# Bias attention: the first half of the value projection in the third step instead of the fourth

### What is the reference?

```python
x = x + rope_attention(layernorm(x))        # 16 heads of 8
x = x + ffn(layernorm(x))
x = x + bias_attention(layernorm(x))        # 16 heads of 64
x = x + ffn(layernorm(x))

def bias_attention(x, Wq, Wk, Wv, Wo, bo, rel_pos_bias):
    q, k, v = (split_heads(x @ W) for W in (Wq, Wk, Wv))   # (B, 16, T, 64)
    logits = einsum('bhqd,bhkd->bhqk', q, k)
    logits = logits + causal + pos_bias(rel_pos_bias, T)   # causal: -inf above the diagonal
    probs = softmax(logits / 64)
    out = einsum('bhqk,bhkd->bhqd', probs, v)
    return merge_heads(out) @ Wo + bo
```

### Which lines change?

Job 4, the value projection of the next pair for its first 512 tokens, is done in step 2 instead of step 3. Step 2 had no job; its job stands behind the group of sums over all eight key blocks (32 matmuls) and ahead of the step's five chunks. Step 3 keeps the first output job and job 3. The eviction of job 4 stays with ScalarE and moves with it. Three quantities follow: the place of the items in the ring, the bank of those between the two places, and the item that each waits for. With A for an item that ScalarE evicts and V for VectorE, steps 2 and 3 were `c0A c1V c2A c3V c4V | OUTV 3A 4A c0A c1V c2A c3V c4A c5V` and are `4A c0A c1V c2A c3V c4V | OUTV 3A c0A c1V c2A c3V c4A c5V`.

```diff
 OLD_SUMS_AT = {0: 2, 1: 3}
 JOBS = 6
 OUT = JOBS
-JOBS_AT = [(1,), (2,), (), (OUT, 3, 4), (0, 5, OUT + 1)]
+JOBS_AT = [(1,), (2,), (4,), (OUT, 3), (0, 5, OUT + 1)]
 EXPS_FIRST = [2, 1, 3, 2, 0]
 FIRST_JOB, LAST_JOB = 1, 5
```

### Where does the old version spend its time?

How to read it: one execution, slowest core, us unless ns; L and a number is a source line. 1 busy time by engine, 2 the same in 40 slices (tenths; PEclk the granted TensorE clock), 3 DMA queues, 4 the chain that set the end, 5 groups by cost and what they waited for, 6 DMA issues and landing times.

```text
span 1811.0 us, 35612 instructions
## 1 busy us (share of the span) xinstructions
PE 1730.9 (96%) x12121; PEld 962.6 (53%) x12121; DVE 1220.2 (67%) x2981; ACT 1103.6 (61%) x2591; POOL 637.2 (35%) x983
## 2 busy tenths in 40 slices
PE   6799999999989899999999999999999999999898
PEld 3333333333336566666666666666666666666555
DVE  6888888888737566666666666666666666666654
ACT  5448888888863465665665665656566565566422
POOL 7613322332246333333333333333333333333311
PEclk9779999999999999999999999999999999999999
DMA  4501111111111100000000000000000000000011
GB/s 127 161 2 47 40 35 44 47 40 33 28 39 47 40 11 13 24 13 12 25 13 12 25 13 13 24 13 13 24 13 13 24 13 13 24 13 12 20 41 42
DMA packets 57153, 54.64 MB, mean 30 GB/s; under 512 B 7570, under 2 KB 50354, under 8 KB 56982
## 3 DMA queue, kind: packets, MB, share of 16 engines
q1 hardware_dynamic: 56566, 51.18, 9.9%
q10 hardware_dynamic: 416, 1.25, 0.2%
HBM read 36.84 MB, written 11.56 MB: 27 GB/s over the span
## 4 chain that ended last, share of the span: by engine, by line
PE 72%; ACT 14%; issue 6%; POOL 4%; DVE 4%; DMA 0%; DVEq 0%; POOLq 0%
PE ps L1728 13%; PE ps L1719 12%; PE ps L1756 10%; ACT room L1564 8%; PE ps L832 7%; PE ps L1697 5%; PE ps L794 4%; PE ps L816 4%; PE ps L1708 3%; PE ps L1701 3%; ACT probs L696 2%; PE ps L792 2%; PE ps L1263 1%; PE ps L1270 1%; PE ps L1274 1%
## 5 line engine op out<-in xcount | busy, mean ns | idle before, releaser
L1530 POOL TENSOR_SCALAR room<-room,b_rden 128x256 f32<-128x256 f32 (+7 forms) x512 | 376.5, 749 | 720.1 <-DVE b_rden L1618 720.1
L1564 ACT ACTIVATE room<-room,b_neg_max 128x256 f32<-128x256 f32 (+7 forms) x512 | 394.0, 772 | 247.0 <-DVE b_neg_max L1611 247.0
L1611 DVE CUSTOM_DVE_ANT_0 room<-ps,band 128x256 f32<-128x256 f32 (+7 forms) x512 | 359.8, 754 | 151.6 <-PE ps L1719 106.3
L734 DVE TENSOR_REDUCE row_max<-ps 128x1 f32<-128x512 f32 (+2 forms) x576 | 357.2, 682 | 47.9 <-PE ps L794 45.4
L696 ACT ACTIVATE probs<-ps 128x512 f32<-128x512 f32 (+3 forms) x768 | 316.9, 507 | 54.1 <-PE ps L816 46.3
L1728 PE MATMUL ps<-identf,room 128*128 128x128 f32 x2304 | 316.0, 280 | 11.7 <-ACT pair_qk L1554 2.1
L1728 PEld LDWEIGHTS ps<-identf,room 128*128 128x128 f32 x2304 | 252.8, 141 | 108.9 <-issue 56.6
L1719 PE MATMUL ps<-pair_qk 64*128 64x512 f32 (+3 forms) x1536 | 292.9, 507 | 2.8 <-DVE b_neg_max L1611 2.8
L1628 DVE COPY probsT<-ps 128x256 f32<-128x256 f32 (+2 forms) x256 | 137.0, 540 | 106.1 <-PE ps L1728 106.1
L794 PE MATMUL ps<-stack 64*128 64x128 bf16 (+2 forms) x1280 | 178.7, 274 | 8.3 <-issue 6.8
L1719 PEld LDWEIGHTS ps<-pair_qk 64*128 64x128 f32 x1536 | 130.3, 187 | 101.1 <-issue 87.8
(11 more groups left out here) (176 smaller groups left out, 1945.7 us busy)
## 6 DMA issues: line engine op xcount, KB each, us to landing
band<-bias_rows_dram SPq DMA_DIRECT2D x64, 128.0 KB, 2.1
stack<-qk_parts_dram SPq DMA_DIRECT2D x64, 96.0 KB
qk_parts_dram<-room SPq DMA_DIRECT2D x6, 768.0 KB, 5.1
stack<-qk_parts_dram SPq DMA_DIRECT2D x64, 64.0 KB
bias_rows_dram<-bias_rows_once_dram SPq DMA_DIRECT2D x16, 192.0 KB, 3.8
w_pair<-L_attn_b_Wq SPq DMA_DIRECT2D x33, 64.0 KB, 1.9
w_pair<-L_attn_b_Wk SPq DMA_DIRECT2D x33, 64.0 KB, 2.0
w_pair<-L_attn_b_Wv SPq DMA_DIRECT2D x33, 64.0 KB, 2.0
```

What stands on the lines that cost most here:

```text
L734: dve.reduce_max(dst, src, AX.X).then_inc(p1_max, 1)
L1530: pool.tensor_scalar(p, p, rden[:, slot, k, h:h + 1], 1.0, ALU.mult, ALU.mult).then_inc(norm_done, 1)
L1564: act.activation(p, p, ACT.Exp, bias=mneg[:, slot, k, h:h + 1], scale=-1.0, accum_out=den[:, slot, k, h:h + 1]).then_inc(exp_done, 1)
L1611: dve.tensor_tensor_reduce(out=sc[slot][:, h, lo:lo + w], in0=psS[h][:, lo:lo + w], in1=band[par][:, h, T - w:T], scale=1.0, scalar=-LOW, ...
```

### What were the times without the change?

| | |
|---|---|
| median of the runs | 1814.77 us |
| profiled execution | 1812.8 us, span 1811.0 us |
| mean granted TensorE clock | 0.984 |
| TensorE busy | 1730.9 us, 96% |
| TensorE weight loads | 962.6 us, 53% |
| VectorE busy | 1220.2 us, 67% |
| ScalarE busy | 1103.6 us, 61% |
| GpSimd busy | 637.2 us, 35% |
| transposes of the probabilities (L1728), matmuls | 316.0 us, 2304 |
| chain that ended last, share of TensorE | 72% |

### What was predicted before the run?

The prediction took TensorE to bound the bias attention, so only its stalls count. New waits in step 2 and job 4's weight load, with nothing freed in step 3, summed to about +0.2 us times 31, +6 us: 1,820 us, range 1,811 to 1,827.

### Did it help?

The kernel needs nearly the same time, 0.2% more.

The changed kernel takes 1816.55 us (median of 20 runs, 1816.23 to 1818.81); the kernel before took 1812.93 us (20 runs, 1812.33 to 1815.74) beside it. The ratio is 1.002, with a 95% interval of 1.0014 to 1.0027: slower by 3.6 us, at the edge of the 0.2% from which the prediction counted a change.

What follows compares the result with a forecast made beforehand.

Steps and rivals of the forecast that it cites:

- Only TensorE's own stalls can move the time: Bias attention: TensorE is the bound, busy 1,082.99 of 1,100 us, and the change removes no work.
- Step 3 keeps its stall: Step 3: the move frees nothing, as the third chunk then waits for ScalarE's copy of job 3, ending just as late.
- The stalls of step 3: Step 3 before the change: 16 transposes took 2.50 us against 2.09 us in step 1, so stalls cost 0.41 us.
- A new wait of 0.24 us for the job's copy in step 2: Step 2, third chunk: 0.24 us of idle weight loads behind six transposes, some 0.10 to 0.15 us reaching the matmuls.
- The fourth chunk waits a further 0.05 us for the first chunk's copy: Step 2: the first chunk's copy now stands behind job 4's on ScalarE, an estimated 0.05 us wait.
- nearly free of waits: Step 2 before the change: its transposes take 2.19 us, only 0.10 us above the undisturbed group.
- the sum of +0.2 us a pair: All terms of steps 2 and 3 together: about +0.2 us a pair, times 31, +6 us.
- Job 4 after the sums may show its first weight load: Step 2, job 4 behind the large group of sums: its first weight load may show, up to 0.1 us.
- The way to a faster kernel: Step 3 loses its stall, step 2 hides the new one: 0.3 us times 31, 1,806 us; faster by over 0.2%: 0.14.

### Why was the prediction right in its direction and too large in its sum?

The kernel became 3.6 us slower (1812.93 to 1816.55 us, ratio 1.002, interval 1.0014 to 1.0027). Forecast was 1,820 us from 1814.77 us, a loss of about 6 us, in a range of 1,811 to 1,827 us. The cause of the loss is 0.12 us a pair on TensorE, which is busy for 1,082.72 us of 1,100 us, times 31 pairs: 3.7 us. By the rows of one pair it has two parts. The job's first weight load stands uncovered behind the sums (its first matmul lasts 0.38 us instead of 0.27 us), and the first matmul of the transposes, which now follow the job and not the sums, gives 0.06 us back (0.27 us instead of 0.33 us): 0.05 us. The waits for free PSUM banks in step 2 grew from 0.22 us to 0.29 us: 0.07 us. A kernel with the job in its new place, but with only a quarter of its copy made, parts the two: a pair takes 34.26 us there, against 34.21 us before the change and 34.34 us after it.

- Only TensorE's own stalls can move the time: right. VectorE, ScalarE and GpSimd had part of their work moved by about a microsecond in each pair, and outside job 4 and the transposes of step 2 no group of TensorE changed by more than 0.01 us.
- Step 3 keeps its stall: right. Its transposes took 2.50 us before and after, since their third chunk now waits 0.36 us for the copy of the second key job, in the place of 0.37 us for that of the value job. With three quarters of that value copy left out in the kernel before, 10.1 us were saved (1802.95 us against 1813.09 us), which is what could be had there (9.6 us by the rows, after later waits of the group had changed too) and what the move did not collect. The stalls of step 3 were put at 0.41 us, the difference from step 1. They are 0.60 us before the change: 0.35, 0.05 and 0.20 us before the sixth, ninth and fourteenth transpose.
- A new wait of 0.24 us for the job's copy in step 2, of which 0.10 to 0.15 us reach the matmuls: the wait came (0.26 us of idle weight loads), and 0.24 us of it reached the matmuls. This term was put too small.
- The fourth chunk waits a further 0.05 us for the first chunk's copy: it does wait 0.05 us, but that is less than the 0.13 us before the change. **Here lies the step that failed: the waits that step 2 already had were left out.** The prediction took step 2 of the kernel before as nearly free of waits, since its transposes took 2.19 us, close to the 2.09 us of step 1. Step 1 has waits of its own (its eighth and twelfth transposes add 0.24 and 0.16 us instead of 0.11 us), so it was no undisturbed measure, and step 2 had 0.13 us before its fourth chunk and 0.09 us before its fifth. The new wait ahead of them took their place: all three bank waits together grew by 0.07 us, not by 0.15 to 0.20 us. Two errors, a new wait put too small and old waits left out, worked against each other: by luck the sum of +0.2 us a pair is nearer to the measured 0.12 us than its account of the waits would have it. With only a quarter of the job's copy made in the changed kernel, the new wait went and both old ones returned, for a gain of 0.07 us a pair (1815.11 us, ratio 1.0009, interval 1.0 to 1.0018).
- Job 4 after the sums may show its first weight load, up to 0.1 us: it shows 0.11 us in the job, and 0.05 us net. With the whole job ahead of the sums, where its copy has 3.39 us of cover, the kernel was slower still, 1819.83 us: there job 4 costs 1.09 us instead of 0.89 us. Directly behind another projection, in step 1, it costs 0.89 us, and the kernel took 1814.12 us, no measurable difference from before.
- The way to a faster kernel, the loss of step 3's stall for a time of 1,806 us, did not come. In the kernels with a full copy the stall stayed with whichever projection stands directly ahead of the chunks.
- The forecast also started 1.8 us too high, from the median of three runs (1814.77 us); the longer series gave 1812.93 us.

A waiting transpose ended 0.38 to 0.39 us after the copy that it waited for. In step 2 after, the job's copy ends at 1058.05 + 0.59 = 1058.64 us and the seventh transpose at 1057.85 + 1.17 = 1059.02 us. In step 2 before, VectorE's copy of the second chunk ended at 1054.03 + 0.56 = 1054.59 us and the thirteenth transpose at 1053.12 + 1.86 = 1054.98 us. This shows which copy each wait hangs on, also where no idle time of the weight loads is shown for it.

The Trainium skill, page "TensorE: Matmul & The Clock Gate", section "LDWEIGHTS (loading the stationary operand)", puts a weight load at its columns divided by 1.2, in ns, which is 107 ns for 128 columns. The trace agrees with it for the pace of the transposes (0.11 us each). What an uncovered load of 128 columns costs here is another matter: it added 0.11 us to the first matmul of the job and 0.05 us to that of the transposes. The records of the two loads differ by as much (0.19 and 0.14 us).

### What carries over to other kernels?

Where a ring of buffers limits a full engine, removing one item from a step lets the item ahead of it take over the same wait, and a new wait early in a group swallows the later ones: add up the waits of the whole group, from the starts of neighbouring groups, and not the new one alone. A neighbouring group is a measure of "undisturbed" only once its single matmuls have been looked at. Of the places tried, the small job was cheapest directly behind another job whose weights have the same 128 rows and 128 columns. Here it cost 0.05 us more, net, between the sums and the transposes, and 0.20 us more between the scores and the sums.

### What did the runs show of the hardware?

- Behind the sums, whose weights have 64 columns, the first weight load of a group with 128 columns isn't covered. Its record starts with its matmul (both at 1056.85 us, job 4 behind the sums), and that matmul lasts 0.38 us; where the load is covered it starts 0.11 us earlier (1057.74 against 1057.85 us, transposes behind the job) and the first matmul lasts 0.27 us. The transposes behind the sums, before the change, are uncovered too (both records at 1053.12 us), but their first matmul lasts only 0.33 us: their load takes 0.14 us, that of the job 0.19 us.
- With the job between the scores and the sums its two edges cost 0.20 us together, twice what had been expected.
- TensorE shows as busy throughout a group of 16 transposes and yet waited inside it: 0.22 us in step 2 before the change, and in step 3 0.35 us before the sixth transpose alone (it ends at 1.17 us, the fifth at 0.71 us, and an undisturbed one takes 0.11 us).
